# Two graph attention layers: second value product in f16 parts, gate bias on TensorE, and new orders on every engine

**Profile.** How to read it: one execution, slowest core, us unless ns; L and a number is a source line. 1 busy time by engine, 2 the same in 40 slices (tenths; PEclk the granted TensorE clock), 3 DMA queues, 4 the chain that set the end, 5 groups by cost and what they waited for, 6 DMA issues and landing times.

```text
span 1898.9 us, 54590 instructions
## 1 busy us (share of the span) xinstructions
PE 1839.2 (97%) x21129; PEld 1374.6 (72%) x21129; DVE 1704.8 (90%) x4013; ACT 1787.4 (94%) x4372; POOL 1306.0 (69%) x1576
## 2 busy tenths in 40 slices
PE   2699999999999999999999999999999999999997
PEld 1377777777777777777777777777777777777776
DVE  7899999999999999999999999999999999999984
ACT  4899999999999999999999999999999999999993
POOL 4576776776776776776776776776776776776762
PEclk9899999999999999999999999999999999999999
DMA  3556657666666656666656666666656666656653
GB/s 123 109 109 132 132 118 131 133 118 135 130 122 130 131 122 129 135 119 131 132 120 134 129 123 131 129 123 131 132 120 130 133 120 132 130 121 128 131 110 72
DMA packets 753889, 237.31 MB, mean 125 GB/s; under 512 B 717536, under 2 KB 752864, under 8 KB 753632
## 3 DMA queue, kind: packets, MB, share of 16 engines
q1 hardware_dynamic: 753632, 233.83, 60.9%
HBM read 31.61 MB, written 25.17 MB: 30 GB/s over the span
## 4 chain that ended last, share of the span: by engine, by line
PE 93%; DVE 3%; DMA 1%; ACT 1%; issue 1%; POOL 0%; SPq 0%; POOLq 0%; DVEq 0%
PE ps L688 14%; PE ps L691 13%; PE ps L689 13%; PE ps L725 9%; PE ps L741 6%; PE ps L793 4%; PE ps L754 4%; PE ps L707 3%; PE ps L710 3%; PE ps L704 3%; PE ps L786 3%; PE ps L783 3%; PE ps L780 3%; PE ps L738 2%; PE ps L756 2%; PE ps L683 2%
## 5 line engine op out<-in xcount | busy, mean ns | idle before, releaser
L326 POOL TENSOR_TENSOR eh<-fexp,hq 128x384 f32<-128x384 f32 x128 | 208.8, 1632 | 228.2 <-DVE fexp L579 228.2
L371 ACT ACTIVATE lk<-lk,mx 128x128 f32<-128x128 f32 x1024 | 312.1, 394 | 0.0
L688 PE MATMUL ps<-whi,h0T 128*128 128x384 f16 x768 | 254.2, 332 | 10.7 <-DMA h0T<-h0n 10.7
L689 PE MATMUL ps<-wlo,h0T 128*128 128x384 f16 x768 | 253.1, 330 | 0.0
L333 POOL TENSOR_TENSOR h0n<-h,h0n 128x384 f16<-128x384 f32 x128 | 117.3, 917 | 182.2 <-ACT h0n L417 182.2
L412 ACT ACTIVATE p<-ps,mx 128x128 f32<-128x128 f32 x768 | 212.8, 391 | 1.8 <-DVE mx L566 1.8
L527 DVE SCALAR_TENSOR_TENSOR qkT<-ps,inv,qkb 128x768 f32<-128x768 f32 x128 | 130.2, 1017 | 86.0 <-PE ps L710 86.0
L725 PE MATMUL ps<-vp,p1T 128*128 128x65 f32 x1536 | 196.0, 277 | 0.9 <-ACT p1T L439 0.9
L725 PEld LDWEIGHTS ps<-vp,p1T 128*128 128x128 f32 x1536 | 181.3, 192 | 1.3 <-ACT p1T L439 1.1
L427 ACT ACTIVATE lk<-lk,mx 128x128 f32<-128x128 f32 x512 | 169.3, 450 | 5.7 <-DVE mx L613 5.7
L691 PE MATMUL ps<-whi,h0T 128*128 128x384 f16 x768 | 169.1, 330 | 0.0
(11 more groups left out here) (162 smaller groups left out, 6698.6 us busy)
## 6 DMA issues: line engine op xcount, KB each, us to landing
xin<-in_x SPq DMA_DIRECT2D x128, 192.0 KB, 2.8
out_x<-res SPq DMA_DIRECT2D x128, 192.0 KB, 2.3
rows_d<-sdT SPq DMA_DIRECT2D x384, 2.0 KB
adj<-in_adj SPq DMA_DIRECT2D x16, 128.0 KB, 2.6
h0T<-h0n SPq DMA_TRANSPOSE x128, 2.7
p0Tb<-p0m SPq DMA_TRANSPOSE x128, 2.8
p0Ta<-p0n SPq DMA_TRANSPOSE x128, 4.1
h1T<-h1n SPq DMA_TRANSPOSE x128, 2.8
```

The source lines that it names most:

```text
L326: nc.gpsimd.tensor_tensor(eh[:, g % 2, :], fexp[:, g % 2, :], hq[:, g % 4, :], ALU.subtract).then_inc(s["eh"], 1)
L371: last = nc.scalar.activation(lk[:, g % 3, h, :], lk[:, g % 3, h, :], ACT.Exp, bias=mx0[:, g % 2, h:h + 1])
L688: mm(dst, xT[:, 0, c, :], whi[:, w, c, :], start=(c == 0), stop=False)
L689: mm(dst, xT[:, 0, c, :], wlo[:, w, c, :], start=False, stop=False)
```

**Old kernel.**

| | before |
|---|---|
| median of 3 runs | 1902.46 us (1902.26 to 1902.99) |
| the profiled execution | 1901.18 us, span 1898.9 us, granted clock 0.993 |
| busy share of the span | PE 97%, PEld 72%, DVE 90%, ACT 94%, POOL 69% |
| chain that ended last | PE 93%, DVE 3%, DMA 1%, ACT 1%, issue 1% |
| POOL in 1000 to 1100 us | 70.75 us busy |
| L533 DVE gate bias, 128x384 from PSUM | 608 ns |
| L606, L608, L622, L633 DVE, the four writes of sdn | 177, 149, 190, 280 ns |
| L417 ACT cast of h0n, 128x384 | 562 ns |
| L383 ACT tanh of gb from SBUF, L389 ACT tanh of th from PSUM | 524, 581 ns |
| L617, L601, L579 DVE, 128x384 in SBUF | 551, 548, 552 ns |
| L350 POOL hp low, L346 POOL cxn low | 892, 920 ns |

**Task.**

```python
def gat(h, adj, W, b, w_src, w_dst, H_w, H_b):          # layer 0
    hp = einsum('bnd,ade->bane', h, W); th = tanh(hp)
    z = leaky(th @ w_src + swap(th @ w_dst), 0.2)
    attn = softmax(where(~adj, -999.0, z))
    feat = elu(heads_joined(attn @ hp + b))
    gate = sigmoid(h @ H_w.T + H_b)
    return gate * feat + (1.0 - gate) * h

def mha(h, Wq, bq, Wk, bk, Wv, bv, Wf, bf, adj):        # layer 1
    q, k, v = heads(h @ Wq + bq), heads(h @ Wk + bk), heads(h @ Wv + bv)
    p = softmax(q @ k.T / sqrt(64) + where(adj, 0.0, NEG))
    return heads_joined(p @ v) @ Wf + bf

x = x + gat(relu(layernorm(x)), adj, ...)
x = x + mha(relu(layernorm(x)), ..., adj)
```

**Patch.**

- The turned probabilities and the values of layer 1 are written as f16 high and low parts: ScalarE writes the high parts, VectorE the low ones. The product is three f16 matmuls a head in place of one in f32 (which ran as two instructions).
- The gate bias is split once into three bf16 parts on three rows, and TensorE adds it by one more matmul ahead of the gate's projection. The tanh then reads PSUM; VectorE's add is gone.
- The output bias is still added on GpSimd (`x1b`), two steps later.
- The columns `sdn` are laid out anew (96 columns in place of 120, two writes in place of four), and the key rows move by one DMA in place of three.
- `ths` and the high part of `h0n` move to GpSimd; the low parts of `hp` and `cxn` move from GpSimd to VectorE.
- PSUM banks are dealt out anew, and the order of work and the lag of the stages change on every engine.

```diff
         qkT = sb("qkT", [P, 2, 2, KC, N])
-        vp = sb("vp", [P, 3, HEADS, DH + 1])
+        vp = sb("vp", [P, 3, 2, HEADS, DH + 1], F16)
         p1 = sb("p1", [P, 2, HP, KC, N])
-        p1T = sb("p1T", [P, 2, HP, KC, N])
+        p1T = sb("p1T", [P, 2, 2, HP, KC, N], F16)
         mx1 = sb("mx1", [P, 2, HP, KC])
...
-        B_G, B_HH, B_SD, B_ZZ, B_PV0, B_QK = 1, 0, 4, 5, 5, 6
-        B_V, B_S, B_P1T, B_PV1, B_O = 4, 2, 2, 4, 5
+        B_G, B_HH, B_SD, B_ZZ, B_PV0, B_QK = 1, 0, 7, 5, 5, 2
+        B_V, B_S, B_P1T, B_PV1, B_O = 6, 1, 2, 4, 4
...
+        def sd_cols(i, q):
+            return sdn[:, i, :].rearrange("p (n q j r) -> p n q j r", q=2, j=AB, r=4)[:, :, q, :, 0:4:3].rearrange("p n j k -> p k n j")
+
+        def sd_ones(i):
+            return sdn[:, i, 9:96:16]
...
+                if 0 <= t - 3 < NB:
+                    g = t - 3
+                    after(sp, "sdT", g)
+                    sp.dma_start(rows_d[9:96:16, g % 2], sdT[0:96:4, g % 2, :]).then_inc(dst_flat[g % 2], 16)
...
-                    g = t - 2
-                    after(sp, "sdT", g)
-                    for n in range(3):
-                        sp.dma_start(rows_d[32 * n + 24:32 * n + 26, g % 2],
-                                     sdT[96 + 2 * AB * n:96 + 2 * AB * (n + 1), g % 2, :]).then_inc(dst_flat[g % 2], 16)
...
+            def three_parts(row, parts, a, b, done):
+                step(nc.gpsimd.tensor_scalar(row, row, a, b, ALU.mult, ALU.mult))
+                step(nc.gpsimd.tensor_copy(parts[:], row[0:96]))
+                step(nc.gpsimd.tensor_tensor(rest, row[0:96], parts[:], ALU.subtract))
+                step(nc.gpsimd.tensor_copy(part[64:96], rest[64:96]))
+                step(nc.gpsimd.tensor_copy(parts[32:64], rest[32:64]))
+                nc.gpsimd.tensor_tensor(parts[64:96], rest[64:96], part[64:96], ALU.subtract).then_inc(bias_split, 1)
+                pool.wait_ge(bias_split, done)
...
+                    after(pool, "h0", g)
+                    nc.gpsimd.tensor_copy(h0n[:, g % 2, 0], h0[:, g % 3, :]).then_inc(s["h0_hi"], 1)
...
+                    after(pool, "th", g)
+                    nc.gpsimd.tensor_tensor(ths[:, g % 2], th[:, g % 2, :].unsqueeze(1).to_broadcast([P, 2, D]), w_ds[:],
+                                        ALU.mult).then_inc(s["ths"], 1)
+                if 0 <= t - 8 < NB:
+                    g = t - 8
+                    nc.gpsimd.tensor_tensor(x1b[:, g % 4, :], x1[:, g % 4, :], bfr, ALU.add).then_inc(s["x1b"], 1)
...
+                    nc.scalar.mul(vp[:, g % 3, 0, :, 0:DH], ps[:, B_V, 0:D].rearrange("p (h e) -> p h e", e=DH),
+                                  fac[:, W_V:W_V + 1]).then_inc(s["v_hi"], 1)
+                    after(act, "p1T_mm", g)
+                    nc.scalar.mul(p1T[:, g % 2, 0], two_banks(B_P1T, KC), PS).then_inc(s["p1_hi"], 1)
...
+                    after(act, "gate_mm", g)
+                    nc.scalar.activation(gb[:, g % 4, :], ps[:, B_G, 0:D], ACT.Tanh, scale=fac[:, W_G:W_G + 1]).then_inc(s["tg"], 1)
...
-                    after(act, "p1T_mm", g)
-                    nc.scalar.copy(p1T[:, g % 2], two_banks(B_P1T, KC)).then_inc(s["p1T"], 1)
...
-                    after(dve, "gate_mm", g)
-                    nc.vector.scalar_tensor_tensor(gb[:, g % 4, :], ps[:, B_G, 0:D], inv[:, W_G:W_G + 1], hbr[:], ALU.mult,
-                                                   ALU.add).then_inc(s["gb"], 1)
...
+                    after(dve, "cx_hi", g)
+                    nc.vector.tensor_tensor(cxn[:, g % 2, 1], cx[:, g % 2, :], cxn[:, g % 2, 0], ALU.subtract).then_inc(s["cx_lo"], 1)
+                if 0 <= t - 3 < NB:
+                    g = t - 3
+                    nc.vector.tensor_copy(sd_cols(g % 2, 0), sd32[:, g % 2, :].rearrange("p (k n j) -> p k n j", k=2, j=AB)).then_inc(s["sd_hi"], 1)
...
+                    after(dve, "hp_hi", g)
+                    nc.vector.tensor_tensor(hp[:, g % 3, 1, :, 0:E], hp32[:, g % 2], hp[:, g % 3, 0, :, 0:E], ALU.subtract).then_inc(s["hp_lo"], 1)
+                    after(dve, "sd_hi", g)
+                    nc.vector.tensor_tensor(sd_cols(g % 2, 1), sd32[:, g % 2, :].rearrange("p (k n j) -> p k n j", k=2, j=AB), sd_cols(g % 2, 0),
+                                            ALU.subtract).then_inc(s["sd_lo"], 1)
...
+                    after(dve, "v_hi", g)
+                    nc.vector.scalar_tensor_tensor(vp[:, g % 3, 1, :, 0:DH], ps[:, B_V, 0:D].rearrange("p (h e) -> p h e", e=DH), fac[:, W_V:W_V + 1], vp[:, g % 3, 0, :, 0:DH], ALU.mult,
+                                                   ALU.subtract).then_inc(s["v_lo"], 1)
...
+                    after(dve, "p1_hi", g)
+                    nc.vector.scalar_tensor_tensor(p1T[:, g % 2, 1], two_banks(B_P1T, KC), PS, p1T[:, g % 2, 0], ALU.mult,
+                                                   ALU.subtract).then_inc(s["p1_lo"], 1)
...
-            def project(dst, xT, w):
+            def project(dst, xT, w, bias=None, stop=True):
+                if bias is not None:
+                    mm(dst, sel_b[:], bias[:], start=True, stop=False)
                 for c in range(KC):
-                    mm(dst, xT[:, 0, c, :], whi[:, w, c, :], start=(c == 0), stop=False)
+                    mm(dst, xT[:, 0, c, :], whi[:, w, c, :], start=(c == 0 and bias is None), stop=False)
                     mm(dst, xT[:, 0, c, :], wlo[:, w, c, :], start=False, stop=False)
                 for c in range(KC):
-                    last = mm(dst, xT[:, 1, c, :], whi[:, w, c, :], start=False, stop=(c == KC - 1))
+                    last = mm(dst, xT[:, 1, c, :], whi[:, w, c, :], start=False, stop=(c == KC - 1 and stop))
                 return last
...
-                    after(pe, "p1T", g)
-                    for h in range(HEADS):
-                        last = mm(ps[:, B_PV1, h * (DH + 1):(h + 1) * (DH + 1)], p1T[:, g % 2, h % 2, h // 2, :], vp[:, g % 3, h, :],
-                                  start=True, stop=True)
-                    last.then_inc(s["pv1_mm"], 1)
...
+                    after(pe, "tg", g - 1)
+                    project(ps[:, B_G, 0:D], h0T[:, g % 2], W_G, hb3).then_inc(s["gate_mm"], 1)
...
+                    after(pe, "p1_lo", g)
+                    for h in range(HEADS):
+                        last = values_of(ps[:, B_PV1, h * (DH + 1):(h + 1) * (DH + 1)], p1T[:, g % 2, :, h % 2, h // 2, :], vp[:, g % 3, :, h, :])
+                    last.then_inc(s["pv1_mm"], 1)
```

More of the change, by code:

```diff
@@ L162, in w32 @@
             return flat.rearrange("p (c n) -> p c n", n=D)
-        w_loaded = [sem(f"w_loaded{i}") for i in range(14)]
+        w_loaded = [sem(f"w_loaded{i}") for i in range(16)]
         setup_pool = sem("setup_pool")
@@ L232, in body @@
                     sp.dma_start(xin[:, g % 6, :], x[g]).then_inc(x_loaded[g % 6], 16)
+                if 0 <= t - 7 < NB:
+                    g = t - 7
+                    after(sp, "h1_lo", g)
+                    sp.dma_start_transpose(h1T[:, g % 2].rearrange("p q c n -> p (q c) n"),
+                                           h1n[:, g % 2].rearrange("p q d -> p (q d)")).then_inc(h1T_moved[g % 2], 16)
+                if 0 <= t - 1 < NB:
+                    g = t - 1
+                    after(sp, "h0_lo", g)
+                    sp.dma_start_transpose(h0T[:, g % 2].rearrange("p q c n -> p (q c) n"),
+                                           h0n[:, g % 2].rearrange("p q d -> p (q d)")).then_inc(h0T_moved[g % 2], 16)
                 if 0 <= t - 4 < NB:
@@ L288, in _ @@
             nc.gpsimd.memset(tops[:, W_Q:W_Q + 1], W_TOP * SCALE).then_inc(consts_set, 1)
+            nc.gpsimd.memset(sel_b[:], 0.0).then_inc(consts_set, 1)
+            pool.wait_ge(consts_set, 13)
+            for n in range(3):
+                nc.gpsimd.affine_select(out=sel_b[:], in_=sel_b[:], compare_op=ALU.not_equal, fill=1.0, base=-32 * n,
+                                        pattern=[[0, P]], channel_multiplier=1).then_inc(consts_set, 1)
+                pool.wait_ge(consts_set, 14 + n)
             for m in (identb, identh, rows_d, sdn):
@@ L293, in _ @@
             pool.wait_ge(setup_pool, 4)
-            nc.gpsimd.memset(src_ones, 1.0).then_inc(setup_pool, 1)
+            for i in range(2):
+                nc.gpsimd.memset(sd_ones(i), 1.0).then_inc(setup_pool, 1)
             nc.gpsimd.memset(hp[:, :, 0], 1.0).then_inc(setup_pool, 1)
             nc.gpsimd.memset(hp[:, :, 1], 0.0).then_inc(setup_pool, 1)
-            nc.gpsimd.memset(vp[:], 1.0).then_inc(setup_pool, 1)
-            pool.wait_ge(setup_pool, 10)
-            count = 10
+            nc.gpsimd.memset(vp[:, :, 0], 1.0).then_inc(setup_pool, 1)
+            nc.gpsimd.memset(vp[:, :, 1], 0.0).then_inc(setup_pool, 1)
+            pool.wait_ge(setup_pool, 12)
+            count = 12
             for m in (identb, identh):
@@ new lines, in body @@
+            def body(t):
+                if t == 2:
+                    pool.wait_ge(scales_set, 1)
```

(192 more changed lines are left out.)

452 lines of the change are left out of this document (157 added, 295 removed).

**Forecast.** VectorE was to become the limit at 13.82 us a graph; with 0.1 us for waits 13.92 us, 0.32 less, times 128 is 41 us saved; with about 3 us more at the start, 1864 us, range 1842 to 1892.

**Effect.** Run time went up by 8.6%.

The changed kernel took 2064.99 us (median of 4 runs, 2063.57 to 2066.49) beside 1902.36 us of the kernel before (4 runs): a ratio of 1.0856 (95% interval 1.0837 to 1.0874), 163 us slower. The span of the profiled execution is 2064.3 us.

The account below looks back on a forecast made before the run.

Parts of the forecast that it names:

- the price of VectorE's work: VectorE's load per graph: 13.05 us, less 2.36 for work leaving, plus 3.13 for work arriving, 13.82 us; it becomes the limit.
- That last term: 0.1 us a graph added to VectorE's 13.82 us for waits among three nearly equally full engines, giving 13.92 us.
- TensorE's terms: On TensorE, the value product falls from 1.38 to 0.54 us and one added bias matmul costs 0.16 us.
- the bias pass: On TensorE, one more matmul of 384 columns for the gate bias, 0.16 us a graph.
- TensorE's sum: TensorE's time per graph falls by about 0.68 us to 13.56 us.
- 13.36 us a step: ScalarE, from 13.86 us: loses the h0n cast (0.56 us), pays some 0.06 us more reading the gate from PSUM.
- 10.8 us: GpSimd's load per graph rises from 10.1 to about 10.8 us and stays behind the other engines.
- The start: Start and drain, 80 us before, gain perhaps 3 us from the GpSimd steps that split the gate bias.
- The way to a slower kernel: VectorE keeps its earlier 1.19 us idle per graph on its larger load: period 15.01 us, time 2001 us; slower given 0.11.

**Why the prediction was wrong.**

The forecast was 1864 us, faster; the kernel took 2065 us beside 1902 us, slower.

**The main cause: VectorE waits for GpSimd inside its own instructions.** In the changed kernel VectorE is 99.8% busy, and about 2.0 us of each 15.3 us step are waits that no idle column shows: 0.70 us in the low part of hp, a subtraction of 384 columns (1242 ns against 546 ns for the same shape), about 0.80 us in the cast of 24 elements (991 ns; written as a reduction over one element it takes about 0.2 us with its wait gone) and 0.53 us in the add to 8 elements (685 against 156 ns). With the cast and the add written as reductions and the low part of hp moved two instructions earlier, new waits came up at their neighbours and the kernel took 1975 us; with these new meetings moved apart too (GpSimd's xh later, its h1n only after VectorE's x, a second add as a reduction), all work kept, it took 1912 us. So 153 of the 163 us went with the waits. With two of GpSimd's low parts replaced by zeros, in the orders of the 1975 us kernel, it took 1907 us.

This is what the Trainium skill says, "SBUF — State Buffer", section "Who interferes with whom": a VectorE instruction with two inputs in SBUF contends with a GpSimd instruction that reads SBUF; a copy, cast or operation with a scalar can, where its operands meet the conditions, enter a mode that takes the pair of ports shared with GpSimd; a reduction never contends; and in such a mode whoever issues first holds the pair for its whole instruction. The traces agree: the add ended 0.03 us and the cast 0.05 us after the GpSimd instruction they had met, hp low ran its last 0.42 us only after it, and as reductions both small instructions were at 0.16 and 0.20 us beside a running GpSimd. A two-input operation at the spot of the add (fexp) waited, 1007 ns. Not every small instruction waits: two operations with a scalar on a single column took 0.20 and 0.15 us beside the same GpSimd instruction that held up the add.

**The step that failed: the price of VectorE's work.** The forecast subtracted and added durations of the kernel before, came to 13.82 us a step for VectorE and put 0.1 us on top for waits among all engines. That last term failed: the waits came to about 2.0 us a step. Durations from an order in which VectorE hardly waited for GpSimd were carried to a new order in which it does. The kernel before had such meetings too, but there it was GpSimd that waited, and it could afford it. The timeline of that kernel:

```profile
1000.73 0.95 DVE L584 TENSOR_TENSOR ths<-th,w_ds 128x768 f32<-128x768 f32 x1
...
1000.89 1.65 POOL L326 TENSOR_TENSOR eh<-fexp,hq 128x384 f32<-128x384 f32 x1 [1.75 <-DVE fexp L579]
```

GpSimd's eh took 1.65 us, begun 0.16 us after VectorE's two-input ths, which ran for another 0.79 us. In the changed kernel it starts 0.15 us behind another two-input operation, the low part of cx, which runs for another 0.40 us, and takes 1.25 us. Both times it ends about 0.85 us after VectorE's instruction. GpSimd was 71% busy before and TensorE set the pace, so the wait cost nothing. The forecast did not use the 1.65 us.

**VectorE's own work was less than forecast.** 15.34 us less about 2.0 us of waits is some 13.3 us, against 13.82 us. The single durations were close: the low part of the probabilities 0.95 us (1.02 forecast), of the values 0.61 (0.61), of cx 0.55 (0.55). But VectorE's instructions overlap by about 0.08 us, so an instruction lengthens the step by less than its duration: from 900 to 1300 us, the low part of the probabilities puts off the next start by 0.86 us. Counted by these distances the work that left VectorE is 1.96 us (2.36 forecast) and the work that came, without waits, 2.50 us (3.13). The other 0.3 us fell at instructions that both kernels have, most of it at the two layer-norm statistics (0.56 to 0.42 us and 0.55 to 0.47 us). In the old order one of them stood directly ahead of the instruction that reads it and the other ahead of a wait for TensorE; that this is the reason was not tried.

**TensorE's terms were right, and were worth nothing here.** The value product fell from 1.38 to 0.56 us (0.54 forecast), the bias pass costs one matmul of 384 columns (0.16 us). TensorE then idled 8%. In the two kernels without most of VectorE's waits the step was 14.04 to 14.08 us, above the 13.56 us of TensorE's sum and above the 13.92 us of the forecast: of the 0.66 us that TensorE saved 0.16 to 0.20 us reached the step. The chain there runs from TensorE's scores through about 2.5 us of ScalarE and back, and TensorE loses about 0.34 us at that hand-over. That the step would fall without it was not tested.

**ScalarE did not get lighter.** The forecast gave it 13.36 us a step. From 600 to 1600 us ScalarE was busy 13.9 us of each step in the changed kernel and 13.8 us in the kernel with zeros (13.86 before), so that in the latter both ScalarE and TensorE were busy 98% of the time. The cast that left it is worth 0.40 us from start to start, but the new high part of the values puts off the next start by 0.65 us where the old write took 0.48 us, and one group of four exponentials by 1.30 us where it took 1.17 us. GpSimd came to 11.4 us with its own waits, not 10.8 us, and was not what held the step.

**The start was mis-sized.** The forecast gave the start 3 us more; VectorE first took up the result of the q and k projections 21.0 us later (106.7 against 85.7 us). The attention of layer 1 starts two steps later in the pipeline than before and the weights are prepared in later steps. How the 21 us divide between the two was not tried. In the kernels with a 14.04 to 14.08 us step, below the 14.24 us of before, this point came at 104.9 and 107.3 us; that is why they still took 1907 and 1912 us.

**The way to a slower kernel** that the forecast named, VectorE keeping 1.19 us of idle time, did not happen: it had none. That forecast of 2001 us came nearer to the measured time, but by another mechanism.

**What to carry to other kernels.**

Before work is moved between VectorE and GpSimd, or their orders are changed, look in the timeline at which GpSimd instructions run while VectorE has a two-input, cast or scalar-add instruction: a tiny instruction near 1 us, with no idle time before it, holds a wait. Mending the one instruction moves the wait to the next that reads two tiles; what helped here was to write the small ones as reductions, and to make GpSimd wait where it has time to spare. Operations with one of their inputs in PSUM did not wait either: in the changed kernel the output sum `res` and the low part of the probabilities started while GpSimd's 1.81 us ths ran and took 0.61 and 0.95 us. A busy share of 100% is not proof of work, and durations from a trace hold only as long as the two engines keep meeting as they did.

**What was not expected of the hardware.**

- An addition to 8 numbers a partition took 0.69 us and a cast of 24 numbers 0.99 us, in every step; as reductions with the same results they took 0.16 and 0.20 us.
- The wait works both ways, by who starts first: GpSimd's cast of 384 columns took 1.55 us where it began 0.03 us behind VectorE's subtraction of 1024 columns, and ended 0.37 us after it.
- An f16 matmul of 65 columns followed the one before it after 0.031 us, so three of them a head took 0.56 us for six heads, where one f32 product a head took 1.38 us.
